# Self attention in a perceiver layer: one activation table for logarithm and exponential, and the softmax weights turned in the middle of a step

### Which function is being tuned?

```python
x = x + cross_attention(ctx, layernorm(x), mask)      # 16 batches, 64 tokens, 256 features
x = x + self_attention(layernorm(x), W_attn, W_proj)  # where the change acts
x = x + switch_head(layernorm(x), ...)

def self_attention(x, W_attn, W_proj):                # H = 16 heads of D = 16, t = 64
    q, k, v = split(einsum('btc,fc->btf', x, W_attn), 3)
    scores = einsum('bhqd,bhkd->bhqk', q, k) / sqrt(D) + alibi_bias_causal
    att = softmax(scores, axis=-1)
    y = einsum('bhqk,bhkd->bhqd', att, v)
    return einsum('btc,oc->bto', y, W_proj)

def layernorm(x): return (x - mean(x)) / sqrt(var(x) + 1e-5)
```

### Which lines change?

ScalarE loads one table that has both logarithm and exponential, once, ahead of the self attention's first logarithm, and the exponential's table is named behind the cross attention's square root. The turning of the normalised weights (`T0`, `T1`) moves on TensorE from the end of the step to behind the queries and keys. ScalarE's copies of the turned weights move from the start of the step after it to behind the copies of the values, in the same step.

```diff
             act.activation(rstd[:, :], rstd[:, :], ACT.Sqrt).then_inc(root, 1)
+            act.preload_act_table_set("exp_and_others")
             for use in lead:
...
     def uses_in(step):
-        kinds = [("X", step), ("O", step - 3), ("QK", step), ("Y", step - 3), ("V", step - 2), ("X2", step - 4), ("L", step - 5),
-                 ("T0", step - 2), ("T1", step - 2)]
+        kinds = [("X", step), ("O", step - 3), ("QK", step), ("T0", step - 2), ("T1", step - 2), ("Y", step - 3), ("V", step - 2),
+                 ("X2", step - 4), ("L", step - 5)]
...
+        act.preload_act_table_set("natural_log_exp_and_others")
         act.wait_ge(n1, NT + 1)
         act.activation(rstd1[:, :], ve1[:, :], ACT.Ln).then_inc(n1_log, 1)
...
         for step in range(STEPS):
-            if has(step - 3):
-                n = step - 3
-                for i in range(2):
-                    if i == 0 and n >= 2:
-                        act.wait_ge(uses_full, place[("O", n - 2)] + 1)
-                    copy((f"T{i}", n), pT[:, n % 2, 4 * i:4 * i + 4, :].rearrange("p g q -> p (g q)"), bank((f"T{i}", n)), t_out)
             if has(step):
...
                     act.activation(VB[tok_rows(h), n % 2, :, :, h * DK:h * DK + DK].rearrange("p b g e -> p (b g) e"),
                                    bank(("V", n))[tok_rows(h), 0:DM].rearrange("p (g e) -> p g e", e=DK), ACT.Copy).then_inc(v_out, 1)
+            if has(step - 2):
+                n = step - 2
+                for i in range(2):
+                    if i == 0 and n >= 2:
+                        act.wait_ge(uses_full, place[("O", n - 2)] + 1)
+                    copy((f"T{i}", n), pT[:, n % 2, 4 * i:4 * i + 4, :].rearrange("p g q -> p (g q)"), bank((f"T{i}", n)), t_out)
             if has(step - 4):
```

### What did one profiled run look like?

How to read it: one execution, slowest core, us unless ns; L and a number is a source line. 1 busy time by engine, 2 the same in 40 slices (tenths; PEclk the granted TensorE clock), 3 DMA queues, 4 the chain that set the end, 5 groups by cost and what they waited for, 6 DMA issues and landing times. The chain is left out here.

```text
span 1418.8 us, 35940 instructions
## 1 busy us (share of the span) xinstructions
PE 1318.5 (93%) x14426; PEld 1134.4 (80%) x14426; DVE 966.5 (68%) x2482; ACT 848.6 (60%) x1562; POOL 633.2 (45%) x502
## 2 busy tenths in 40 slices
PE   6889999999999999999999967758979999999997
PEld 5578988898898889888988846646868888888885
DVE  7466676667757776777677425325978888888887
ACT  4357767767777777677777736655634444444442
POOL 2624343443334333433342014332147776777764
PEclk9989999999999999999999968768989999999998
DMA  4423323233323333232222241000011011110000
GB/s 128 121 50 81 79 75 80 74 78 79 83 72 79 77 78 77 61 99 77 63 74 63 56 171 62 2 1 1 1 60 61 1 60 60 60 38 23 1 1 30
DMA packets 70293, 86.47 MB, mean 61 GB/s; under 512 B 18304, under 2 KB 56944, under 8 KB 68848
## 3 DMA queue, kind: packets, MB, share of 16 engines
q1 hardware_dynamic: 70128, 84.18, 21.4%
HBM read 54.78 MB, written 3.15 MB: 41 GB/s over the span
## 5 line engine op out<-in xcount | busy, mean ns | idle before, releaser
L458 ACT ACTIVATE pT<-ps,mcols 128x512 f32<-128x512 f32 (+1 forms) x416 | 309.1, 775 | 94.1 <-PE ps L391 56.6
L514 POOL TENSOR_TENSOR cL<-ctx,cH 128x512 fp32r<-128x512 f32 (+1 forms) x64 | 122.9, 1921 | 441.1 <-ACT cH L417 359.3
L470 DVE TENSOR_TENSOR kHL<-ps,kHL 64x512 fp32r<-64x512 f32 (+2 forms) x256 | 146.7, 573 | 191.0 <-ACT kHL L430 186.5
L477 DVE CUSTOM_DVE_ANT_0 ps<-ps,mneg 128x512 f32<-128x512 f32 (+1 forms) x384 | 231.9, 650 | 33.7 <-PE ps L354 31.3
L390 PE MATMUL ps<-qh,kHL 128*128 128x256 f32 (+1 forms) x832 | 218.9, 286 | 0.1
L391 PE MATMUL ps<-q,k 128*128 128x256 f32 (+1 forms) x832 | 214.5, 281 | 0.0
L354 PE MATMUL ps<-kHL,qh 128*128 128x512 f32 (+2 forms) x512 | 174.7, 374 | 8.8 <-issue 5.2
L1498 ACT ACTIVATE f_part<-late_ps,f_gate 128x256 f32<-128x256 f32 x256 | 107.4, 471 | 112.1 <-PE late_ps L1608 112.1
L1457 POOL TENSOR_TENSOR f_acc<-f_acc,f_part 128x512 f32<-128x512 f32 x128 | 165.4, 1292 | 14.5 <-ACT f_part L1498 14.5
L1515 DVE SCALAR_TENSOR_TENSOR f_vh<-late_ps,f_gate,f_vh 128x128 f32<-128x128 f32 x448 | 157.2, 351 | 21.0 <-PE late_ps L1580 0.8
L390 PEld LDWEIGHTS ps<-qh,kHL 128*128 128x128 f32 (+1 forms) x832 | 153.7, 185 | 8.1 <-ACT pT L458 1.6
(11 more groups left out here) (201 smaller groups left out, 2923.9 us busy)
## 6 DMA issues: line engine op xcount, KB each, us to landing
k<-kHL SPq DMA_DIRECT2D x192, 128.0 KB, 2.4
ctx<-in_ctxT SPq DMA_DIRECT2D x32, 512.0 KB, 4.5
vraw<-in_vw SPq DMA_DIRECT2D x8, 1024.0 KB, 5.1
oraw<-in_ow SPq DMA_DIRECT2D x8, 1024.0 KB, 7.1
ctx<-in_ctxT SPq DMA_DIRECT2D x16, 321.0 KB, 4.0
ctx<-in_ctxT SPq DMA_DIRECT2D x16, 256.0 KB, 4.2
m<-in_mask SPq DMA_DIRECT2D x16, 200.1 KB, 4.1
q_store<-pT SPq DMA_DIRECT2D x2, 1024.0 KB, 4.9
```

The costliest lines, as they stand in the source:

```text
L458: act.activation(pT[0:kw, g % PTR, c], psS[0:kw, u % 3, :], ACT.Exp, bias=s["mcols"][0:kw, 1, t, b:b + 1], scale=s["mcols"][0:kw, 0, t, b: ...
L470: v.tensor_tensor(kHL[par][other, 2 * i + g, k0:k0 + w], bank(n)[rows, 0:w], kHL[par][rows, 2 * i + g, k0:k0 + w].bitcast(F32), ALU.subtra ...
L477: v.tensor_tensor_reduce(bank(n)[:, 0:w], bank(n)[:, 0:w], bias, 1.0, -3e38, ALU.add, ALU.max, mx[:, par, i, c:c + 1]).then_inc(maxed, 1)
```

### How long did it take before?

| | |
|---|---|
| time, median of 3 | 1421.13 us (1418.73 to 1421.98) |
| profiled execution: time, span | 1420.67 us, 1418.8 us |
| TensorE busy, whole span | 93% |
| ScalarE busy, whole span | 60% |
| last piece of the self attention on ScalarE (L969) ends | 959.39 us |
| ACT_TABLE_LOAD, 815 to 1000 us | 18, mean 1283 ns |
| GpSimd's early split of the switch head's query and key weights (L1213), once in step 4, once in step 5 | 1.27 us at 897.40 |
| granted TensorE clock, 855-870, 885-900, 900-915, 930-945 us | 1.00, 0.73, 0.73, 0.77 |

### Faster or slower?

Change in run time: -0.53%.

The changed kernel takes 1411.22 us (median of 7, 1409.56 to 1413.02); the kernel before, run beside it, took 1418.73 us (median of 7). The ratio is 0.9947, 95% interval 0.9931 to 0.9963: faster by 7.5 us, with 5 to 10 us inside the interval. The profiled execution took 1411.03 us with a span of 1409.2 us, against 1420.67 and 1418.8 us before.

The account below looks back on a forecast made before the run. ScalarE was taken to set the step, with a second cycle of 11.3 us capping the gain from removed table loads. Step gains of 1, 2, 1, 1, 2, 0, 0 and 4.5 summed to 11.5 us: 1409.6 us, range 1404.5 to 1415.5.

Parts of the forecast that it names:

- ScalarE's list sets the step: Steady step of 13.32 us in the kernel before: ScalarE is on the cycle and idles only for TensorE, twice.
- The loads' 20.5 us: ScalarE, eight steps: two table loads a step removed, 2.57 us each step, 20.5 us in all, as upper bound.
- second cycle, of 11.3 us: Full step, exponential through GpSimd's scaling, transposes, projection and copies to exponential: 11.3 us with hops, gain about 2 us.
- steps 4 and 7: Full steps of the self attention, forecast to gain 2 us each, not 2.57.
- The two steps behind the early weight split: Steps 5 and 6, behind GpSimd's 1.27 us weight split: forecast to gain only about 1 us each.
- Steps 8 and 9: Late steps lacking new queries, already at 11.7 and 11.3 us: forecast to gain nothing.
- Step 10: Step that loses its tables and finds its weights already turned: from 9.2 to about 4.7 us, gain 4.5.
- The head of the stage: Start of the stage, which waits for the ALiBi table's transfer: forecast to gain nothing.
- step 3: First step counted in the forecast's sum of gains: forecast to gain 1 us.
- Sum 11.5 us: All gains of steps 3 to 10 together, 11.5 us; the next stage starts earlier by as much.
- 1409.6 us: Predicted time of the whole changed kernel, range 1404.5 to 1415.5; faster by over 0.2% given 0.92.
- Held up by waits at the low clock: Strongest other way: TensorE waits for GpSimd, full steps take 13.8 us or more, 1424 us; slower given 0.03.

### Why the time fell by 7.5 us

The change joined two parts that work against each other: one activation table in place of two loads a step, and the turning of the softmax weights moved to the middle of the step. (A step runs from one exponential of the inverse root to the next; step 7 is a full one, 13.32 us before the change and 10.63 after. The clock is TensorE's, as a share of full speed.) The single table alone makes the kernel 35.6 us faster (1386.18 against 1421.75 us, ratio 0.9749). The move of the turning alone makes it 11 us slower (1432.83 us, ratio 1.0075). Together they gave the ratio 0.9947, so beside the table the move took back 2.0% of the time, some 28 us. Most of those 28 us is one wait: turned in the middle of the step, the weights must first be scaled by GpSimd, whose list puts this behind the next stage's rows and, in two steps, behind a weight split as well. TensorE waited for it seven times, 14.8 us in all, and its clock fell behind some of these waits. With that scaling put ahead of both in GpSimd's list the ratio became 0.9805, so 20 of the 28 us came back.

Beside the table the move costs more than alone. The traces suggest why, without a run that shows it by itself: with the loads in place the move also shortens TensorE's waits at the start of the steps (24.8 us ahead of the products with the values become 0.6, with 8.3 us more ahead of queries and keys), and the single table had already cut those 24.8 us to 6.3.

Point by point:

- *ScalarE's list sets the step, and its table loads lie on the cycle.* Right. Without the loads and with nothing else changed, step 7 went from 13.32 to 7.87 us. One reading in it was wrong: ScalarE was said to idle twice for TensorE in that step, and the trace has three such waits, of 1.02, 3.31 and 0.47 us. The Trainium skill (ScalarE: Activation LUTs, "Table sets: the hidden batching unit") says that logarithm and exponential share one set, so that the pair needs one load; the trace agrees, with one load of 1283 ns left where 18 stood.
- *The loads' 20.5 us are the upper bound of the gain.* Wrong, and the step of the forecast with the largest miss. It priced the removed time alone. The loads also made TensorE wait 2.94 us in a step (0.29 us with the table alone), and behind that wait the clock fell: queries and keys took 3.78 us, and 2.05 us once the wait was short. Filling the wait with 16 needless products, with all loads in place, made the kernel 11 us faster (ratio 0.9923) and held the clock over 50 us at 1.00 where it had been 0.76. Such full steps took 11.05, 11.05 and 10.53 us; less 2.57 us of loads that is within 0.1 us of the 8.39, 8.39 and 7.87 us that the table alone gave. So the table is worth its 20.5 us and, by these steps, most of another 15 through the clock. That bound hid that the table alone would beat the whole change.
- *The scaled weights form a second cycle, of 11.3 us in a full step.* Right in mechanism, and near in size where nothing else came in: steps 4 and 7 were forecast to gain 2 us each and gained 1.89 and 2.69. The 0.7 us more in step 7 (10.63 us) is the clock too: the sum took the time from the projection to the values from a row at the low clock, 1.65 us, and it was 0.95. But it was told as a cycle that "comes up behind" the loads, when the move had made it: in the old order the same scaled weights were never waited for, and steps went down to 7.9 us.
- *The two steps behind the early weight split gain 1 us each.* Mis-sized: they gained -0.20 and 0.10. The split's 1.27 us was counted, the clock was not. TensorE waited 2.69 us in step 5, and then transposes, projection and values took 1.50, 1.91 and 1.49 us where step 7 shows 1.06, 1.03 and 1.15. With the split moved behind the scaling the two steps fell to 10.76 and 10.59 us.
- *Steps 8 and 9 gain nothing.* Mis-sized: 0.74 us gained and 1.35 lost. In step 9 a wait of 3.73 us was followed by transposes of 1.94 us; in step 8 the wait was 3.24 us and they took 1.07.
- *Step 10 gains 4.5 us.* Right: 4.38 us.
- *The head of the stage gains nothing, and step 3 gains 1 us.* The traces have 2.16 us up to the exponential of step 3, but none of it by the forecast's way. Already at ScalarE's second copy of the queries (850.07 against 852.44) the profiled changed kernel was 2.37 us ahead, before any weights were turned: 0.8 us from the transfer of the ALiBi values (their copy at 840.21, not 841.01), 1.6 us because the scores, queries and keys of the next tiles ran at the higher clock (queries and keys 2.05 us, not 2.67). Neither part of the change goes with that: the same products took 2.90 us in the profile of the table alone and 2.05 us in that of the move alone, and 2.05 us in the kernel before with the needless products, which differs from it only behind this point. From there to the exponential of step 3 the changed kernel lost 0.2 us.
- *Sum 11.5 us.* Too large by 3.5 us. Read from the two traces, the forecast's own terms gave 8.0 us: -0.2 in step 3, 1.89 in step 4, -0.7 in steps 5, 6, 8 and 9 (2 forecast), 2.69 in step 7 and 4.38 in step 10. With the 2.4 us of the head that is, but for 0.1 us, the 10.3 us up to the end of the self attention, and 9.6 us over the whole span. The repeated runs, on which the head of one profiled execution has no hold, say 7.5 us, between 5 and 10.
- *1409.6 us.* The time came out at 1411.22 us, nearer than the saving did, and that is luck in part: the forecast started from 1421.13 us, and the kernel before measured 1418.73 us beside the changed one. Within the sum, too, a gain that was too small (step 7) hid a part of those that were too large.
- *Held up by waits at the low clock, the change could end slower.* This danger was real, and a part of it happened: in steps 5, 6 and 9. What kept the sign was the single table: with the loads left in, the same order was 11 us slower, though its clock over 870-920 us was 0.97 and that of the whole change 0.93. A higher clock alone did not make the order pay.

The order of the PSUM banks (the four result buffers of TensorE, used in turn) is a smaller second cause, and less surely shown. The transposes of the next stage's rows waited 1.49 us in six steps until ScalarE had copied the turned weights out of the bank, behind the copies of the values. With the copies put first, on top of the early scaling, that wait went from 9.7 to 3.7 us in all and the ratio from 0.9805 to 0.9774, with intervals that overlap a little. The copies were not put first without the early scaling. What is left up to 0.9749, the table alone, some 3.5 us, was not taken apart.

### What carries over to other kernels?

A wait of TensorE is paid twice where the clock falls behind it, so price a removed delay by the delay plus the same work at the two clocks, and take both from rows. When a change has two parts, price each part alone from the trace: here one part was worth 35.6 us and the other cost most of it. Before work is moved to another place in a step, look up when its inputs are ready there, and put the producer of those inputs as early in its own engine's list as its own inputs allow. Before a saving in a trace is put down to a change, look at the stretch ahead of the change: here 2.4 of 10.3 us had come there.

### What did the runs show of the hardware?

- Behind many of its waits of 2 to 4 us TensorE's granted clock fell, and needless matmuls in the wait held it: 1.00 over 870-920 us with 16 of them a step (2.17 us), 0.76 without. The length of the wait alone did not decide it: in the changed kernel the transposes ran at the higher level behind a wait of 3.24 us and partly at the lower one (1.27 us where 1.06 is usual) behind one of 2.20 us. With the turning moved and the loads kept, steps of 12.9 to 16.0 us had a clock of 0.97 over 870-920 us.
- A switch of tables took 1.28 us and nothing beside it here. Logarithm and exponential start within 0.02 us of the end of their load, and from the one to the other it is 1.51 us, against 0.22 to 0.24 us in the changed kernel without a load. The rows of the kernel before:

```profile
905.85 1.28 ACT L974 ACT_TABLE_LOAD   x1
...
907.15 0.20 ACT L974 ACTIVATE a_rstd<-a_ve 128x1 f32<-128x1 f32 x1
907.37 1.28 ACT L976 ACT_TABLE_LOAD   x1
908.66 0.20 ACT L976 ACTIVATE a_rstd<-a_rstd 128x1 f32<-128x1 f32 x1
```

  The Trainium skill (ScalarE: Activation LUTs, "What ACT_TABLE_LOAD costs") gives a drain of about 1380 ns beside the 1283 ns of the load; the 1283 ns agree to the nanosecond, the drain does not show in this trace, and here the measurement decides.
